# A new order of the filter's steps, folds in smaller operations, and no filler matmuls in the filter

## What was changed

There were one list for both halves, in which small letters named steps of the half before (`i2.0` stands inside the next half's F steps); now there is one list over both halves, small letters being steps of the second half. The W steps are gone from it. `fold_step` does its sum and difference of the two image halves in smaller pieces: two operations of 512 elements in a partition become four of 256, for VectorE and GpSimd alike, with the semaphore counts raised to match.

```diff
--- before.py
+++ after.py
@@ -862,18 +862,20 @@
     row = lambda ap: ap.rearrange("p (h s w) -> p h s w", s=2, w=W // 2)
     out = lambda ap: ap.rearrange("p (h w) -> p h w", w=W // 2)
     lo, hi = xs[:, t, 0:HALF], xs[:, t, HALF:N]
-    eng.tensor_tensor(ev[:, t, :], lo, hi, ALU.add).then_inc(done, 1)
-    eng.tensor_tensor(hi, lo, hi, ALU.subtract).then_inc(done, 1)
-    eng.wait_ge(done, base + 2)
+    for c in (slice(0, QUAD), slice(QUAD, HALF)):
+        eng.tensor_tensor(ev[:, t, c], lo[:, c], hi[:, c], ALU.add).then_inc(done, 1)
+    for c in (slice(0, QUAD), slice(QUAD, HALF)):
+        eng.tensor_tensor(hi[:, c], lo[:, c], hi[:, c], ALU.subtract).then_inc(done, 1)
+    eng.wait_ge(done, base + 4)
     e, o = row(ev[:, t, :]), row(hi)
     for k, op in enumerate((ALU.add, ALU.subtract)):
         eng.tensor_tensor(out(xs[:, t, k * QUAD:(k + 1) * QUAD]), e[:, :, 0, :], e[:, :, 1, :], op).then_inc(done, 1)
-    eng.wait_ge(done, base + 4)
+    eng.wait_ge(done, base + 6)
     for k, op in enumerate((ALU.add, ALU.subtract)):
         eng.tensor_tensor(out(ev[:, t, k * QUAD:(k + 1) * QUAD]), o[:, :, 0, :], o[:, :, 1, :], op).then_inc(done, 1)
 
 
-FOLDS = 6
+FOLDS = 8
 
 
 def busy_work(pe, same, bank, count):
@@ -1153,17 +1155,16 @@
         EI = 2 * QT
 
 
-        ORDER = [(w[0], int(w[1]), int(w[3])) for w in """
-            G1.0 F0.0 F0.1 G2.0 i2.0 G3.0 F0.2 F0.3 e2.0 i2.1 e2.1 A0.0 G4.0 G5.0 G6.0 F1.0 G7.0 F1.1 N0.0 A0.1 M0.0
-            F1.2 A0.2 F1.3 N0.1 H0.0 A0.3 M0.1 A1.0 W3.0 F2.0 F2.1 H0.1 A1.1 N0.2 W3.0 A1.2 W5.0 F2.2 F2.3 B0.0 A1.3 M1.0 B0.1
-            B0.2 H1.0 M1.1 F3.0 A2.0 B0.3 B0.4 H1.1 A2.1 F3.1 M2.0 A2.2 W4.0 A2.3 B1.0 B1.1 M2.1 F3.2 B1.2 H2.0 F3.3 B1.3 A3.0
-            B1.4 D0.0 H2.1 A3.1 T0.0 D0.1 T0.1 A3.2 W6.0 B2.0 D0.2 A3.3 M3.0 B2.1 T0.2 T0.3 B2.2 M3.1 W2.0 I0.0 H3.0 B2.3 B2.4 H3.1 I0.1 E0.0 B3.0
-            T0.4 B3.1 T0.5 E0.1 B3.2 T0.6 I1.0 T0.7 E1.0 B3.3 B3.4 I1.1 E1.1
+        STEPS = [(int(w[0].islower()), w[0].upper(), int(w[1]), int(w[3])) for w in """
+            G1.0 F0.0 F0.1 G2.0 G3.0 F0.2 F0.3 G4.0 G5.0 G6.0 A0.0 G7.0 N0.0 F1.0 A0.1 F1.1 M0.0 F1.2 A0.2 H0.0 F1.3 M0.1 A0.3
+            A1.0 F2.0 F2.1 N0.1 H0.1 A1.1 F2.2 N0.2 B0.0 A1.2 M1.0 B0.1 B0.2 H1.0 F2.3 M1.1 A1.3 B0.3 B0.4 A2.0 H1.1 A2.1 F3.0
+            M2.0 A2.2 A2.3 B1.0 B1.1 F3.1 M2.1 F3.2 B1.2 H2.0 F3.3 D0.0 B1.3 D0.1 B1.4 H2.1 A3.0 A3.1 T0.0 T0.1 D0.2 A3.2 B2.0
+            B2.1 T0.2 T0.3 B2.2 A3.3 M3.0 M3.1 B2.3 I0.0 H3.0 H3.1 B2.4 I0.1 E0.0 B3.0 T0.4 B3.1 T0.5 B3.2 T0.6 I1.0 T0.7 E0.1
+            B3.3 B3.4 f0.0 E1.0 f0.1 I1.1 E1.1 f0.2 f0.3 I2.0 E2.0 E2.1 I2.1 a0.0 f1.0 a0.1 f1.1 m0.0 a0.2 f1.2 f1.3 h0.0 m0.1
+            a0.3 a1.0 h0.1 f2.0 a1.1 m1.0 f2.1 a1.2 a1.3 b0.0 f2.2 h1.0 b0.1 b0.2 m1.1 a2.0 f2.3 a2.1 h1.1 b0.3 b0.4 a2.2 m2.0
+            f3.0 a2.3 b1.0 m2.1 b1.1 f3.1 b1.2 f3.2 h2.0 b1.3 h2.1 b1.4 a3.0 a3.1 f3.3 b2.0 b2.1 a3.2 b2.2 a3.3 m3.0 m3.1 b2.3
+            h3.0 b2.4 h3.1 i0.0 e0.0 i0.1 b3.0 b3.1 e0.1 b3.2 i1.0 e1.0 b3.3 b3.4 i1.1 e1.1 e2.0 i2.0 i2.1 e2.1
             """.split()]
-
-
-        STEPS = [(k - what.islower(), what.upper(), j, n) for k in range(TURNS + 1) for what, j, n in ORDER
-                 if k - what.islower() in range(TURNS)]
 
         @block.sync
         def _(sp):
```

## What the kernel has to compute

```python
# --- layer 0 ---
x = x + attention(_gn(x), w_qkv, b_qkv, w_proj, b_proj)   # 768 channels, 1024 tokens, 12 heads
# --- layer 1 ---
x = x + _L1_conv_ref(_gn(x), w1, b1, w2, b2)

def _L1_conv_ref(x, w1, b1, w2, b2):
    ...
    xf = jnp.fft.rfft2(xv, axes=(-2, -1), norm='ortho')
    ...
    xr, xi = _complex_mul(xr, xi, w1)          # 8 blocks of 96 channels
    xr, xi = _complex_add(xr, xi, b1)
    magnitude = jnp.sqrt(xr * xr + xi * xi + 1e-08)
    mask = (magnitude > SPARSITY_THRESHOLD).astype(xr.dtype)
    xr = xr * mask
    xi = xi * mask
    xr, xi = _complex_mul(xr, xi, w2)
    xr, xi = _complex_add(xr, xi, b2)
    ...
    out = jnp.fft.irfft2(xf, s=(H, W), axes=(-2, -1), norm='ortho')
```

## Where the time went without the edit

| | us |
|---|---|
| time, median of 3 (lowest to highest) | 622.06 (621.12 to 622.4) |
| profiled execution, its own time | 621.17 |
| profiled execution, span of its slowest core | 619.4 |
| TensorE busy | 600.2 (97%) |
| VectorE busy | 445.1 (72%) |
| ScalarE busy | 382.8 (62%) |
| GpSimd busy | 123.5 (20%) |

### Its profile

The page is one execution under the profiler, slowest core; times in us unless marked ns, Lnnn a source line. Parts: engine busy times, 40 slices in busy tenths (PEclk is TensorE's granted clock), DMA queues, the critical chain, the costliest instruction groups (busy, mean ns, idle before and its releaser), DMA issues.

```text
span 619.4 us, 8844 instructions; the slowest of 8 cores (614.9 to 619.4 us)
## 1 busy us (share of the span) xinstructions
PE 600.2 (97%) x3198; PEld 497.0 (80%) x3198; DVE 445.1 (72%) x631; ACT 382.8 (62%) x618; POOL 123.5 (20%) x140
## 2 busy tenths in 40 slices
PE   6999999999999999999999999999998999999996
PEld 5789999888877777777777777777777878989996
DVE  4864334553457888897897897886795978987777
ACT  2553232232358988988998998899842035674872
POOL 3100000000030211210220110020073417655005
PEclk9899999999999999999999999999999999999999
DMA  8276977763247964755774582500063025122002
GB/s 249 63 235 226 253 201 224 216 193 137 103 155 182 220 132 107 156 123 116 158 148 121 117 174 70 98 19 18 19 192 102 1 69 166 30 74 99 25 2 103
DMA packets 62019, 78.88 MB, mean 127 GB/s; under 512 B 10100, under 2 KB 44788, under 8 KB 61848
## 3 DMA queue, kind: packets, MB, share of 16 engines
q1 hardware_dynamic: 60104, 72.89, 44.3%
q0 software_dynamic: 1872, 5.43, 2.8%
HBM read 51.96 MB, written 26.29 MB: 126 GB/s over the span
## 4 chain that ended last, share of the span: by engine, by line
PE 77%; DVE 9%; ACT 7%; issue 4%; DMA 3%; SPq 0%; DVEq 0%; ACTq 0%
PE a_ps L587 16%; PE a_ps L590 8%; PE a_ps_m L192 6%; PE p_ps L1065 5%; PE a_ps L238 5%; PE a_ps L239 5%; PE a_ps L722 5%; PE a_ps L720 5%; PE a_ps L721 5%; PE f_ps_b L1275 4%; PE f_ps_a L1256 3%; PE f_ps_i L1297 3%; PE f_ps_f L1238 3%; ACT x L249 2%; DVE a_mx L226 1%
## 5 line engine op out<-in xcount | busy, mean ns | idle before, releaser
L226 DVE TENSOR_REDUCE a_mx<-a_ps_m 128x1 fp32r<-128x1024 f32 x96 | 117.1, 1219 | 31.1 <-PE a_ps_m L192 31.1
L266 DVE TENSOR_TENSOR a_pl<-x,xt 128x1024 fp32r<-128x1024 f32 x96 | 117.8, 1227 | 18.9 <-ACT xt L257 18.7
L249 ACT ACTIVATE x<-a_ps 128x1024 f32<-128x1024 f32 x96 | 98.1, 1022 | 27.6 <-PE a_ps L239 24.0
L257 ACT ACTIVATE xt<-x 128x1024 fp32r<-128x1024 f32 x96 | 101.8, 1060 | 2.8
L587 PE MATMUL a_ps<-vd,xt 128*128 128x512 f32 x288 | 88.1, 394 | 0.0
L238 PE MATMUL a_ps<-a_q,a_k 128*128 128x512 f32 x192 | 76.3, 398 | 0.8 <-ACT x L249 0.8
L720 PE MATMUL a_ps<-xt,vd 128*128 128x512 f32 x192 | 75.4, 393 | 0.5 <-ACT x L284 0.5
L722 PE MATMUL a_ps<-a_pl,vd 128*128 128x512 f32 x192 | 75.6, 394 | 0.0
L721 PE MATMUL a_ps<-xt,vd 128*64 128x512 f32 x192 | 75.5, 393 | 0.0
L239 PE MATMUL a_ps<-a_q,a_k 128*128 128x512 f32 x192 | 75.3, 392 | 0.0
L587 PEld LDWEIGHTS a_ps<-vd,xt 128*128 128x128 f32 x288 | 54.5, 191 | 12.0 <-issue 0.3
(11 more groups left out here) (179 smaller groups left out, 1043.2 us busy)
## 6 DMA issues: line engine op xcount, KB each, us to landing
qk_scr<-x SPq DMA_DIRECT2D x24, 512.0 KB, 3.2
a_q<-qk_scr SPq DMA_DIRECT2D x36, 256.0 KB, 6.0
a_k<-qk_scr SPq DMA_DIRECT2D x36, 256.0 KB, 6.5
wp<-in_L_conv_w_qkv SPq DMA_DIRECT2D x8, 768.0 KB, 6.6
v_scr<-x SPq DMA_DIRECT2D x24, 256.0 KB, 3.4
vd<-v_scr SPq DMA_DIRECT2D x12, 512.0 KB, 8.7
w_scr<-xt POOLq DMA_DIRECT2D x8, 509.2 KB, 4.6
rb<-rec_scr SPq DMA_DIRECT2D x12, 256.0 KB, 4.0
```

The source lines that it names most:

```text
L226: dve.reduce_max(att.mx[:, r, c:c + 1], att.ps_m[:, :], axis=AX.X).then_inc(att.max_read, 1)
L249: act.activation(att.prob[:, s % RP, :], att.ps_s[:, s % RS, :], ACT.Exp, scale=1 / math.sqrt(D)).then_inc(att.exp_done, 1)
L257: act.activation(att.ph[:, s % RP, :], att.prob[:, s % RP, :], ACT.Copy).then_inc(att.hi_done, 1)
L266: dve.tensor_tensor(att.pl[:, w, :], att.prob[:, w, :], f(att.ph[:, w, :]), ALU.subtract).then_inc(att.lo_done, 1)
```

## Forecast, written ahead of the run

The filter's first half was taken as bound by TensorE and VectorE together, its second by TensorE. Moved step 1.0, idle time 1.6 and end 0.3 sum to 2.9 us less: 619.2 us, range 616.4 to 622.6 us.

## On the chip

New time over old: 0.9964, so close to no change.

| | before | after |
|---|---|---|
| time, us, median of 23 runs each on the same chips | 621.76 | 619.41 |
| ratio of the times (95% interval) | | 0.9964 (0.9952 to 0.9975) |
| profiled execution, span of its slowest core | 619.4 | 618.4 |
| the filter, us, on each of the eight cores of the profiled execution | 107.15 on all eight | 103.75 on two, 104.3 to 104.5 on five, 105.9 on one |

The kernel became 0.36% faster, about 2.2 us. Medians leave in some executions that were disturbed on one die; the ratio leaves them out.

What follows compares the result with a forecast made beforehand.

Steps and rivals of the forecast that it cites:

- a sum of 2.9 us: Whole forecast gain: 1.0 us for a moved step, 1.6 us of VectorE's idle time, 0.3 us at the end.
- The two engines share the limit in the first half: Filter: TensorE busy 47.49 and VectorE 46.73 of 50 us in the first half; 39.74 and 29.85 of 40 in the second.
- Fillers stand where TensorE would wait: Filter's first half: the 23 removed fillers take 5.5 us, but in places where TensorE mostly waits for VectorE.
- isn't made less: Filter's first half: VectorE has just 3.3 us of idle time, and the change does not reduce its work.
- a step of the first half's end: One VectorE step (E) moves into the second half, where 10 us of VectorE are free; about 1 us gained.
- half of VectorE's idle time: Filter's first half: the new order recovers 1.6 us of VectorE's 3.3 us of idle time.
- The matrix's low part: Ahead of the first inverse, TensorE waits 0.77 us for GpSimd's matrix; this was counted within the 1.6 us.
- Smaller folds count nothing: Smaller folds could help VectorE where GpSimd slows it (1.70 against 1.15 us); no gain was counted.
- An order can give nothing in the second half but at its ends: Filter's second half: bound by TensorE with the same matmuls; about 0.3 us gained at the end.
- The way to the other side: Without fillers and with longer folds, TensorE's clock halves for some 4 us of matmuls, costing 2 to 4 us; slower: 0.14.

## Afterwards

### Why the prediction was right, and what it had wrong

The main cause of the gain: in the filter's first half VectorE's operations that work in SBUF alone are lengthened while GpSimd works, and the new order of the first half has them lengthened less. The same 27 operations take 17.4 us with GpSimd left near idle; they took 29.1 us before and 24.4 us after, 4.7 us less, with 18 of them lengthened before and 15 after. Of this lengthening 8.1 us before and 4.9 us after stand beside GpSimd's folds, 3.7 and 2.1 us beside its split of the matrix. The first half became 4.6 us shorter (55.8 us to 51.25 us up to the same point of the work, 1.65 us for an inverse step that moved behind it counted back); 0.75 us of this is the seam between the halves. The proof is that with GpSimd left near idle the order's gain turns round: the old order's filter (without its fillers) then takes 99.73 us and the new one's 101.4 us, where they take 107.15 (with fillers) and 103.75 us with GpSimd at work. That 4.7 and 4.6 us agree so well is chance in part: with the folds of before put back into the new order the 27 operations took 23.2 us, 1.2 us less, and the filter 0.2 us more.

Point by point:

- The time. 619.2 us were forecast, 619.41 measured; the filter became 2.7 to 3.4 us shorter on seven cores (1.2 us on one), against a sum of 2.9 us. The agreement of the sums is partly luck, as the terms were others.
- "The two engines share the limit in the first half, the second half is TensorE's." Held.
- "Fillers stand where TensorE would wait, so their 5.5 us are not the gain." Held: with the fillers alone taken out of the old order the kernel took 624.13 us, 1.0036 (1.0016 to 1.0056) of the time before. They were worth something, as they kept the clock at full.
- The step that failed: that VectorE's work "isn't made less". The forecast took 1 us for a step of the first half's end that moves into the second, and 1.6 us for half of VectorE's idle time. The runs showed in its place that VectorE's same operations became 4.7 us shorter. The moved step was sized fairly: it was worth 0.75 us at the seam of the halves. The signs had been read (the mask at 1.70 us in one place and 1.15 us in another) but were put to the size of the folds, not to the order.
- The matrix's low part, for which TensorE waited 0.77 us ahead of the first inverse step. Held: that wait is gone. GpSimd's split now follows its folds at once and ends at 38.7 us of the filter instead of 42.5 us.
- "Smaller folds count nothing." Held in the time: with the old folds put back the kernel took 619.95 us against 619.41. Beneath it are two small things against each other, 0.2 us less at full clock and a wait of TensorE of 1.22 us instead of 0.89 us as the longest, behind which the clock fell on six cores.
- "An order can give nothing in the second half but at its ends", and 0.3 us there. The sign was off: the new list of the second half costs 1.2 us, of which 0.75 us come back at the seam of the halves. With the old order put back there the filter took 103.3 us at full clock, 0.4 us less.
- The way to the other side, a fall of TensorE's clock without fillers. It came true in part, at a smaller price than the 2 to 4 us forecast: on six of eight cores the granted clock fell to 1.2 GHz behind a wait of 1.22 us and cost 0.5 to 0.7 us on five and 2.2 us on one. With 11 fillers put into the three longest waits it stayed at 1.00 on all cores, and the filter took 103.7 to 103.8 us on each.

What stays open: what each move in the first half's list is worth by itself (the first normalisation earlier, the second later, the split earlier) was not tried. The proof with GpSimd near idle rests on one profiled execution of each order, with one core of the old and two of the new at full clock.

The Trainium skill, GPSIMD Engine Reference, section Specifications, says that GpSimd shares its SBUF interfaces with VectorE, and that they contend for VectorE instructions in a 2-port mode or with two SBUF inputs. The traces agree: the mask (two SBUF inputs) takes 0.72 us while GpSimd rests and 1.14 to 2.85 us beside its folds and its split, and the forward step's subtraction, with one input in PSUM, takes 0.45 us in either case.

The Trainium skill, TensorE: Matmul & The Clock Gate, section Part 1, says that the chip passes half the clock pulses when TensorE has been idle and all when it has been busy. The traces agree that there are two levels, with the granted clock at 1.00 or 0.50: with the fillers taken out of the old order the same 12 matmuls of a B step took 1.54 us on a core at the one and 2.62 us on a core at the other.

### What to carry to other kernels

Before ordering steps by the mean length of each operation, look at an operation's longest and shortest case and at what GpSimd does beside it: here the same mask took 0.72 or 2.85 us, and an order in which fewer of VectorE's SBUF operations were lengthened by GpSimd made the gain. Filler matmuls that stood inside waits delayed nothing here and held the clock; without them it fell on six of eight cores behind a wait of 1.22 us, and on none where the longest wait was 0.89 us. When a stage has one length on all cores, measure that stage and not the kernel: here 0.1 us could be told apart, where the kernel's time scattered by over 1 us.

### What was not expected of the hardware

- The clock fell behind single waits of 1.2 to 1.5 us, and not always: the same program with the same waits kept the full clock on two of eight cores.
- A single GpSimd operation of the matrix's split (2.38 us) lengthened a mask of VectorE from 0.72 to 2.85 us, by 2.13 us. VectorE seems to lose nearly all of its progress while it lasts; how the two share their access was not taken apart.
- A memset of GpSimd ahead of the filter held even an operation of VectorE on three elements, and TensorE waited 2.48 us for VectorE's statistics instead of 0.66 us. Timeline of GpSimd and of VectorE on core 1, the old order with GpSimd near idle; this operation takes 0.17 us in the kernel before:

```profile
501.60 2.24 POOL L1525 MEMSET f_di<- 128x2560 f32 x1
```

```profile
501.85 2.00 DVE L111 TENSOR_SCALAR parts<-mv 128x3 fp32r<-128x3 f32 x1
503.89 0.16 DVE L114 SCALAR_TENSOR_TENSOR parts<-mv,parts 128x3 fp32r<-128x3 f32 x1
```

It ended with the memset, at 503.85 us: an operation of 0.17 us ended only with the memset, so here VectorE seems to have stood still and not merely gone slower.
